# VectorE loads a block's ring-slot registers once and keeps them for products and weighing

## The diff under test

The eight registers of a block are loaded once, in step 5 of the block before it, behind the weighing of that step. They are kept over three blocks (products in their own, weighings in the next two), and the second load of the same slots at the head of each block is gone. The loads of block 0 stand ahead of the phase. Both edge phases do so. The helper `slots` that emits the eight loads is the same.

```diff
@@ -1300,20 +1300,18 @@
                                        ALU.mult, ALU.add).then_inc(E_["accd"], 1)
 
             def edge_phase(layer):
+                at = {}
+
                 def turn(B):
                     A = B.on(-1)
-                    first = B.n * ST
-                    now = slots(layer, first) if B.live else None
-                    lo, hi = max(first - 12, 0), min(first - 4, NS)
-                    then = slots(layer, min(lo, NS - ST)) if lo < hi else None
                     for s in range(ST):
                         V_, v = step_at(B, s - 12)
                         W_, w = step_at(B, s - 14)
                         if B.live:
                             if layer == 0:
-                                product(B, s, now[s])
+                                product(B, s, at[B.n][s])
                             else:
-                                el_er(B, s, now[s])
+                                el_er(B, s, at[B.n][s])
                         C, r = step_at(B, s + 6)
                         if layer == 1 and C.live:
                             members(C, r)
@@ -1322,7 +1320,10 @@
                         if s == 6 and A.live:
                             rescaled(A)
                         if V_.live:
-                            weigh(layer, V_, v, then[first + s - 12 - min(lo, NS - ST)])
+                            weigh(layer, V_, v, at[V_.n][v])
+                        if s == 5 and B.on(1).live:
+                            at.pop(B.n - 2, None)
+                            at[B.n + 1] = slots(layer, (B.n + 1) * ST)
                         if s == 0 and A.live:
                             chunk_scans(A)
                         if s == 2 and A.live:
@@ -1339,6 +1340,7 @@
                         if s == 7 and B.live:
                             scores(layer, B)
 
+                at[0] = slots(layer, 0)
                 if layer == 1:
                     for s in range(6):
                         members(Blk(0, 1), s)
```

## The program it belongs to

```python
# layer 0, per edge and head
score = jnp.einsum('ehd,ehd->eh', K[src], Q[dst]) / np.sqrt(HD) + edge_bias
m = jax.ops.segment_max(score, dst, num_segments=n)
ex = jnp.exp(score - m[dst])
denom = jax.ops.segment_sum(ex, dst, num_segments=n)
attn = ex / denom[dst]
out = jax.ops.segment_sum(attn[:, :, None] * V[src], dst, num_segments=n)
# layer 1, per edge and head
e = jax.nn.leaky_relu(el[src] + er[dst], 0.2)
m = jax.ops.segment_max(e, dst, num_segments=N)
e = jnp.exp(e - m[dst])
a = e / jax.ops.segment_sum(e, dst, num_segments=N)[dst]
out = jax.ops.segment_sum(feat[src] * a[:, :, None], dst, num_segments=N)
```

## Baseline

| what | value |
|---|---|
| median of three runs | 6099.34 us (6095.61 to 6106.41) |
| profiled execution, time / span | 6105.02 us / 6103.1 us |
| TensorE busy | 5456.4 us (89%) |
| VectorE busy | 4918.7 us (81%) |
| GpSimd busy | 3719.7 us (61%) |
| ScalarE busy | 3153.0 us (52%) |
| weighing, line 1284, 1,760 times | 703 ns each |

### One profiled run, no edit

One profiled execution on the slowest core, in us unless ns is written; L12 is line 12 of the kernel. 1 busy time (PEld: TensorE's weight loads), 2 busy tenths in 40 slices (PEclk: granted clock), 3 DMA queues, 4 the chain that ended last, 5 costly groups with the idle time before them and its releaser, 6 DMA issues. The chain is left out here.

```text
span 6103.1 us, 127510 instructions
## 1 busy us (share of the span) xinstructions
PE 5456.4 (89%) x26094; PEld 4304.6 (71%) x26094; DVE 4918.7 (81%) x12464; ACT 3153.0 (52%) x10275; POOL 3719.7 (61%) x4022
## 2 busy tenths in 40 slices
PE   8978888888888888887999998899999999999988
PEld 5556666666666666666999997677777777777766
DVE  4479999999999999996777775778778778777764
ACT  3455555555555555552333334555555556555533
POOL 1146666666666666662444445777777777777733
PEclk9999999999999999998999998777777777777789
DMA  5678888888888888883222223777777777777767
GB/s 177 211 225 282 275 271 274 271 271 273 272 273 270 271 273 273 272 269 108 85 84 84 84 84 110 213 222 218 217 219 221 219 219 222 216 217 219 221 194 230
DMA packets 723027, 1313.62 MB, mean 215 GB/s; under 512 B 109087, under 2 KB 502131, under 8 KB 722420
## 3 DMA queue, kind: packets, MB, share of 16 engines
q0 software_dynamic: 200192, 634.41, 37.2%
q1 hardware_dynamic: 444802, 422.18, 23.3%
q10 hardware_dynamic: 77426, 250.73, 10.6%
HBM read 964.16 MB, written 342.73 MB: 214 GB/s over the span
## 5 line engine op out<-in xcount | busy, mean ns | idle before, releaser
L816 PE MATMUL bank<-ev,oh 128*128 128x264 f32 x7040 | 2287.7, 455 | 90.7 <-DVE ev L1284 89.6
L525 POOL DMA_INDIRECT Gf<-kv_tab,srcs x1564 | 1541.1, 985 | 858.9 <-issue 465.4
L525 POOL DMA_INDIRECT Gf<-ft_tab,srcs x1564 | 1600.3, 1023 | 483.2 <-issue 420.1
L816 PEld LDWEIGHTS bank<-ev,oh 128*128 128x128 f32 x7040 | 1465.4, 221 | 346.8 <-DVE ev L1284 126.1
L816 PE MATMUL bank<-Gf 128*128 128x128 f32 (+3 forms) x6480 | 1261.7, 346 | 21.3 <-ACT Gf L805 14.4
L816 PE MATMUL bank<-qs,oht 128*128 128x256 f32 x3520 | 955.7, 394 | 319.9 <-DVE prod L1193 319.8
L1284 DVE TENSOR_TENSOR ev<-Gf,ex 128x528 f32<-128x528 f32 x1760 | 1236.8, 703 | 2.1 <-ACT ex L688 1.3
L816 PEld LDWEIGHTS bank<-Gf 128*128 128x128 f32 x6480 | 965.7, 191 | 220.2 <-issue 98.1
L621 ACT ACTIVATE absd<-lane,dlocs 128x128 f32<-128x128 f32 x3520 | 1112.8, 389 | 4.2 <-DVE bms L1166 3.7
L816 PEld LDWEIGHTS bank<-qs,oht 128*128 128x128 f32 x3520 | 599.6, 190 | 543.8 <-issue 370.9
L1299 DVE SCALAR_TENSOR_TENSOR acc<-acc,same,bank 128x264 f32<-128x264 f32 x1540 | 738.3, 479 | 28.3 <-PE bank L816 25.4
(11 more groups left out here) (160 smaller groups left out, 6095.4 us busy)
## 6 DMA issues: line engine op xcount, KB each, us to landing
sums<-acc ACTq DMA_DIRECT2D x440, 528.0 KB
qs<-q_tab SPq DMA_DIRECT2D x880, 128.0 KB
qs<-dst_tab SPq DMA_DIRECT2D x880, 128.0 KB
Gf<-sums SPq DMA_DIRECT2D x196, 132.0 KB, 2.1
kv_tab<-Gf SPq DMA_DIRECT2D x98, 260.0 KB, 2.1
Gf<-in_x SPq DMA_DIRECT2D x196, 128.0 KB, 2.1
Gf<-kv_tab,srcs POOLq DMA_INDIRECT x1564
Gf<-ft_tab,srcs POOLq DMA_INDIRECT x1564
```

The source lines that it names most:

```text
L525: pool.indirect_dma_start(out=rows[layer][:, m % SLOTS[layer], k, :], out_offset=None, in_=tab, in_offset=bass.IndirectOffsetOnAxis(ap=src ...
L816: return nc.tensor.matmul(o, a, r, start=first, stop=end)
```

## Expected

VectorE was taken to bound layer 0 and TensorE layer 1. From 6099 us, 95 came off for layer 0 (about 105 less some 10) and 10 for layer 1, giving 5994 us, range 5950 to 6035.

## On the chip

The kernel now needs 1.8% less time.

The changed kernel took 5991.72 us (median of four runs, 5990.54 to 5998.6) beside 6101.35 us for the kernel before (four runs): a ratio of 0.982, 95% interval 0.9807 to 0.9832, or 109.6 us less.

What follows compares the result with a forecast made beforehand.

Steps and rivals of the forecast that it cites:

- VectorE bounds layer 0, and nearly all of its idle time is one hole of 1.06 us per block end: Layer 0's edge phase: VectorE busy 2252 of 2400 us, products waiting 116.8 us, about 1.06 us for each of 110 blocks.
- SyncE was named as releaser and was not the cause: Block end: the hole is register loads; rival, SyncE's signal, moved loads adding 74 us, about 6170 us; chance of slower 0.03.
- Sixteen loads of 0.08 us: Block end: 16 register loads fill the hole, by estimate 0.08 us each, 0.67 us for eight.
- loads that aren't hidden would leave half the hole, about 6045 us: Weaker outcome: the loads aren't hidden, half the hole stays and the time is about 6045 us.
- The load hides behind the weighing but for 0.05 to 0.1 us: Step 5: eight loads moved behind a 0.70 us weighing are hidden but for 0.05 to 0.1 us if VectorE's queue goes on.
- 105 us in layer 0, less 10 for crowding: Layer 0: 110 x (1.06 - 0.1) gains about 105 us, less some 10 as TensorE, gathers and DMA come closer.
- Layer 1 gives 10 us: Layer 1: TensorE sets the pace, most saving turns into waiting for its transpose; 10 us gained, up to 50.

## Afterwards

### Why the prediction was right, and where its terms were off

**The main cause.** Each block of the edge phase ends with the scores, an instruction that waits for VectorE's own last reduction. The register loads of the kernel before stood right behind it. There VectorE's queue has nothing but the scores in hand for the datapath while it loads, and VectorE, the bound of layer 0, sat idle between the scores and the first product of the next block: a hole at the end of each of 110 blocks. With the same two loads per block kept but each placed behind a weighing, the kernel took 5990.23 us, as fast as the changed kernel's 5991.72, beside 6103.0 for the kernel before in those runs. With one load put back behind the scores it took 6030.12 us; with that load ahead of the scores, one instruction earlier, 5991.17 us. The change did two things, and the place alone is enough for all of the gain: the sharing of registers adds nothing to it.

**VectorE bounds layer 0, and nearly all of its idle time is one hole of 1.06 us per block end: held, with the hole sized too large.** The idle time ahead of the products fell from 116.8 to 18.7 us, and the phase became 107.8 us shorter. The 18.7 us are waits for gathered rows at the start of the phase, so the hole was (116.8 - 18.7) / 109 = 0.90 us of printed idle time per block end, not 1.06. Printed idle time doesn't hold all of it: back-to-back instructions overlap in the records by some 0.08 us (in the changed kernel the scores start at 1520.21, run 0.28, and the product starts at 1520.42), so a hole costs 0.08 us more than is printed, and 0.98 x 109 = 107 us. The kernel with one load behind the scores bears this out: its layer 0 has 30 us more idle time ahead of the products than the changed kernel's and is 41 us longer.

**SyncE was named as releaser and was not the cause: held.** With both loads moved ahead of the scores, and nothing else, the idle time ahead of the products fell to 18.0 us. At the block end of the kernel before where the product starts at 1507.55 us, SyncE's last signal had come at 1506.8.

**Sixteen loads of 0.08 us: wrong in kind, harmless in the sum.** The prediction spread the 1.33 us from the scores to the product over sixteen loads, eight of them at 0.67 us. The trace has one TENSOR_LOAD for eight registers, 0.596 us in the median; there were two, and without them 0.21 us is left. From this the prediction also drew that loads that aren't hidden would leave half the hole, about 6045 us; one load behind the scores left a third, 6030.12 us. The Trainium skill, page "DMA: Bandwidth & Descriptors", section "Latency and other measured facts", gives a floor of about 600 ns for a `tensor_load`; the trace agrees, with 593 ns as the shortest in the kernel before.

**The load hides behind the weighing but for 0.05 to 0.1 us: held in direction, sized wrongly.** It hides entirely, and not under the weighing that it follows: that one started at 1513.84 us, and the load had run from 1512.2 to 1512.8, under the weighing and the reduction of the step before. The queue was 1.6 us ahead. The Trainium skill, page "Advanced Engine Details and Errata", section "Sequencer Loop", says that the sequencer pushes engine instructions into a queue and reads on; the trace agrees, with three instructions queued ahead of that load (an addition, a product and a weighing). It doesn't agree where an instruction still waits for VectorE's own result: behind the scores the load started only once the last reduction had ended (1505.9 us), at 1506.0.

**105 us in layer 0, less 10 for crowding: the 10 were wrong, the 105 near by luck.** DMA rose from 87% to 89% busy in the steady part, TensorE's granted clock stayed at 1.00, its higher level of 2.4 GHz, and no wait appeared on VectorE in their place. Layer 0 gave 107.8 us where 95 were counted. The 0.96 us per block in the 105 is a hole that is too large (1.06) less a remainder that isn't there (0.1); measured were 0.98.

**Layer 1 gives 10 us: not borne out.** The mechanism held: with the change in layer 1 alone VectorE's wait for the transpose ahead of the first scan rose from 58.5 to 118.1 us in a stretch of 1700, while the wait ahead of the sums fell by 53. But that kernel took 6100.23 us beside 6100.56 (interval of the ratio 0.9987 to 1.0007). The trace of the full change shows 7.6 us less in layer 1, that of layer 1 alone 1.9 us more. And with both loads ahead of the scores, where layer 1's scores waited 97.4 us, layer 1 was 5.3 us shorter than before. Over all seven traces, one of each kernel, layer 1 took 2088 to 2091 us in the five with a faster layer 0 and 2096 to 2098 us in the other two, whatever its own loads did; why is not shown, and between nothing and 8 us the gain of layer 1's own change stays open.

So the total of 5994 us came nearer to the 5991.72 measured than its terms deserve: layer 0 gave 13 us more than counted, layer 1 gave between 2 and 10 less, and the kernel before was taken at 6099 us beside 6101.35.

### What to carry to other kernels

Put a load of registers where the queue is ahead of the datapath by more than the load takes: here behind a weighing that has no wait of its own, where one or two loads per block cost nothing. Don't put it behind a wait for the engine's own last result: there the first load cost 38 us over the kernel and a second 71 more. Idle time at a fixed place of a loop, named after a semaphore that delays nothing elsewhere, is to be looked up on the engine's queue: the loads have rows there, and these tell at once how long they are and where they run. When a change does two things, put one of them back before crediting either: here half the number of loads looked like most of the gain, and was none of it once both were well placed.

### What had not been expected of the hardware

A load of eight registers from SBUF is one instruction of 593 to 600 ns in most places, but in the last step of layer 0's blocks, ahead of the scores and behind the addition, it was recorded as longer: 0.98 and 1.29 us for the first of two, 1.02 us in the median with a single one, while the second of a pair took 0.6 again. At the same place in layer 1 the single load took 0.597 us in the median. What holds it in layer 0 was not settled; with it two loads ahead of the scores left 38.9 us of idle time there, and one left 0.8.

Loads don't start until the instruction ahead that waits for VectorE's own result is released. In the kernel before that was 1506.0 us, where the last reduction had ended at about 1505.9. With one load behind the scores it started 0.05 us after the end of the last reduction at every block end of layer 0's steady part. In step 5 of the changed kernel it was 1512.2 us, 0.5 us behind the end of the product that step 4's reduction waits for; in between the queue worked off four short instructions (two on semaphores, two that compute addresses), from 1511.8 us on. How far the queue is ahead is so set in these kernels by the last such wait and by what the queue itself has to do behind it.
